# Sparse attention: both halves of head 2 weighed on ScalarE and summed on GpSimd, and the projections' rows normalised on ScalarE

## The diff under test

In `attention_select`, `STEPS` goes from 5 to 6. Unit 5 (the second half of head 2) is now multiplied on ScalarE and added on GpSimd, after unit 4 and like it behind the two cuts; VectorE adds units 6 and 7 alone. In `attention_project`, VectorE makes one small tile `shift = -mean * rstd`, and ScalarE normalises rows as `x * rstd + shift`, 128 rows in an instruction, in place of VectorE's subtract and multiply. The first two quarters are normalised ahead of ScalarE's copy of the weights, the others between two copies of index queries.

```diff
+        shift = s.sb("shift", [P, TILES])
...
+        shift_ready = s.sem("shift_ready")
...  VectorE of attention_project
-            def normalize(u, h):
-                dve.wait_ge(transposed.sem, transposed.free(u))
-                for t in range(TPG):
-                    last = nc.vector.tensor_scalar(zs[:, h, t:t + 1, :], btiles(x, b, u, t, 1), bcol(mean, b, u, t),
-                                                   bcol(rstd, b, u, t), ALU.subtract, ALU.mult)
-                last.then_inc(normalized.sem, 1)
...
                 sum_parts(u, 1, kt)
-                if ahead > 1:
-                    normalize(u + 2, h)
                 queries_low(u, h, 3)
                 keys_low(u, h)
 
-            for h in range(2):
-                normalize(h, h)
+            nc.vector.scalar_tensor_tensor(shift[:, :], mean[:, :], -1.0, rstd[:, :], ALU.mult, ALU.mult).then_inc(shift_ready, 1)
             low(0, 0)
...  ScalarE of attention_project
-            nc.scalar.activation(w_high[:, :], w["qk_iqk"], ACT.Copy).then_inc(w_high_kept, 1)
+
+            def normalize(u, h):
+                act.wait_ge(transposed.sem, transposed.free(u))
+                for t in range(TPG):
+                    col = b * BTILES + TPG * u + t
+                    last = nc.scalar.activation(zs[:, h, t, :], x[:, col, :], ACT.Identity, bias=shift[:, col:col + 1],
+                                                scale=rstd[:, col:col + 1])
+                last.then_inc(normalized.sem, 1)
...
-            def turn(u, h, ahead):
+            act.wait_ge(shift_ready, 1)
+            for h in range(2):
+                normalize(h, h)
+            nc.scalar.activation(w_high[:, :], w["qk_iqk"], ACT.Copy).then_inc(w_high_kept, 1)
+            copies(0, 0)
+            for u in range(QUARTERS):
+                h = u % 2
                 for n in range(2):
                     keep_index(u, h, n)
-                if ahead > 0:
+                if u + 1 < QUARTERS:
                     copies(u + 1, 1 - h)
-                for n in range(2, NI):
+                keep_index(u, h, 2)
+                if u + 2 < QUARTERS:
+                    normalize(u + 2, h)
+                for n in range(3, NI):
                     keep_index(u, h, n)
-
-            copies(0, 0)
-            in_turns(act, turn)
...  attention_select
-    STEPS = 5
+    STEPS = 6
...  ScalarE of attention_select, in the loop and ahead of it
-                    weigh(n + 1, 2, (0,))
+                    weigh(n + 1, 2)
...
-            weigh(0, 2, (0,))
+            weigh(0, 2)
```

## The program it belongs to

```python
def _layernorm(x, axis=-1, eps=1e-05):
    m = jnp.mean(x, axis=axis, keepdims=True)
    v = jnp.var(x, axis=axis, keepdims=True)
    return (x - m) / jnp.sqrt(v + eps)
...
def _L1_attn_ref(x, w_qkv, b_qkv, w_o, b_o, w_iq, b_iq, w_ik, b_ik, w_iw, b_iw):
    ...
    head_scores = jax.nn.relu(jnp.einsum('bqhd,bkd->bhqk', iq, ik))
    index_scores = jnp.einsum('bhqk,bqh->bqk', head_scores, iw)
    k = min(TOP_K, S)
    _, top_idx = jax.lax.top_k(index_scores, k)
    mask = jnp.zeros((B, S, S), dtype=bool)
    mask = mask.at[jnp.arange(B)[:, None, None], jnp.arange(S)[None, :, None], top_idx].set(True)
    attn_bias = jnp.where(mask, 0.0, -jnp.inf)
    logits = jnp.einsum('bqd,bkd->bqk', Q, K) * scale + attn_bias
    attn = jax.nn.softmax(logits, axis=-1)
    attn_out = jnp.einsum('bqk,bkd->bqd', attn, V)
    return attn_out @ w_o.T + b_o
...
x = x + _L1_attn_ref(_layernorm(x, axis=-1), ...)
```

## Where the time went without the edit

| what | value |
|---|---|
| time of three runs, median (lowest to highest) | 2142.36 us (2138.5 to 2145.4) |
| time of the profiled execution | 2140.86 us |
| its span | 2139.1 us |
| VectorE busy | 1538.2 us (72%) |
| TensorE matmuls busy | 1556.8 us (73%) |
| ScalarE busy | 1120.6 us (52%) |
| GpSimd busy | 960.4 us (45%) |

### One profiled run, no edit

One profiled execution on the slowest core, in us unless ns is written; L12 is line 12 of the kernel. 1 busy time (PEld: TensorE's weight loads), 2 busy tenths in 40 slices (PEclk: granted clock), 3 DMA queues, 4 the chain that ended last, 5 costly groups with the idle time before them and its releaser, 6 DMA issues. The chain is left out here.

```text
span 2139.1 us, 27460 instructions
## 1 busy us (share of the span) xinstructions
PE 1556.8 (73%) x6887; PEld 1096.0 (51%) x6887; DVE 1538.2 (72%) x4023; ACT 1120.6 (52%) x1695; POOL 960.4 (45%) x772
## 2 busy tenths in 40 slices
PE   3878973757857699276727799997779959977582
PEld 3357761324523477145515566665556636654451
DVE  6326867585631578466976799998659999976777
ACT  2415652562323466133633889886358849853254
POOL 1655770050037377321111877774147747732021
PEclk9979996978769799695958899999879979998586
DMA  7322316000001232200010000000000000000001
GB/s 288 122 64 85 101 62 254 8 0 0 0 23 52 82 104 81 96 1 0 0 39 1 1 0 0 0 0 1 1 1 0 0 0 0 0 1 1 1 1 39
DMA packets 39524, 80.76 MB, mean 38 GB/s; under 512 B 13328, under 2 KB 21520, under 8 KB 38800
## 3 DMA queue, kind: packets, MB, share of 16 engines
q1 hardware_dynamic: 29072, 56.61, 7.5%
q0 software_dynamic: 9216, 19.02, 2.7%
q10 hardware_dynamic: 1152, 4.19, 0.5%
HBM read 39.64 MB, written 40.14 MB: 37 GB/s over the span
## 5 line engine op out<-in xcount | busy, mean ns | idle before, releaser
L2613 PE MATMUL ea_p_s<-e_ikt,ea_iqs 128*128 128x512 f32 x1024 | 298.6, 436 | 33.6 <-ACT ea_relu L2691 25.8
L2691 ACT ACTIVATE ea_relu<-ea_p_s 128x1024 f32<-128x1024 f32 x256 | 249.8, 1030 | 74.6 <-PE ea_p_s L2613 74.6
L2556 POOL TENSOR_TENSOR ea_score<-ea_relu,ea_score 128x1024 f32<-128x1024 f32 x96 | 227.8, 2388 | 63.7 <-DVE ea_prob L2815 48.5
L2613 PEld LDWEIGHTS ea_p_s<-e_ikt,ea_iqs 128*128 128x128 f32 x1024 | 193.2, 196 | 117.6 <-issue 38.8
L2698 ACT ACTIVATE ea_relu<-ea_relu,ea_early_weights 128x1024 f32<-128x1024 f32 x160 | 181.0, 1159 | 6.1 <-POOL ea_early_weights L2542 6.1
L2556 POOL TENSOR_TENSOR ea_score<-ea_relu,e_tiebreak 128x1024 f32<-128x1024 f32 x64 | 151.9, 2377 | 70.1 <-DVE ea_score L2768 40.9
L2795 DVE MAX8 ea_cand<-ea_score 128x8 f32<-128x64 f32 x1024 | 177.7, 255 | 0.0
L2768 DVE SCALAR_TENSOR_TENSOR ea_score<-ea_relu,e_iw,ea_score 128x1024 f32<-128x1024 f32 x96 | 124.5, 1350 | 48.9 <-POOL ea_score L2556 40.9
L2634 PE MATMUL ea_p_l<-ea_probt,e_v 128*128 128x128 f32 x1024 | 124.1, 280 | 6.7 <-ACT ea_probt L2710 6.7
L2634 PEld LDWEIGHTS ea_p_l<-ea_probt,e_v 128*128 128x128 f32 x1024 | 118.9, 195 | 13.1 <-ACT ea_probt L2710 13.1
L2619 PE MATMUL ea_p_l<-e_kt,ea_qs 128*128 128x512 f32 x256 | 121.3, 597 | 2.5 <-DVE g_x L2863 2.5
(11 more groups left out here) (710 smaller groups left out, 4222.4 us busy)
## 6 DMA issues: line engine op xcount, KB each, us to landing
x_slots<-early_zeros SPq DMA_DIRECT2D x16, 650.0 KB, 7.4
y_rows<-early_zeros SPq DMA_DIRECT2D x16, 512.0 KB, 11.5
ae_rows<-x_slots SPq DMA_DIRECT2D x8, 650.0 KB, 5.5
ce_rows<-x_slots SPq DMA_DIRECT2D x8, 650.0 KB, 5.4
ae_weights<-w_top SPq DMA_DIRECT2D x16, 256.0 KB, 3.0
ce_weights<-w_top SPq DMA_DIRECT2D x16, 256.0 KB, 3.0
g_x<-x SPq DMA_DIRECT2D x4, 512.0 KB, 6.0
af_w1t<-w1t_top SPq DMA_DIRECT2D x1, 2048.0 KB, 8.7
```

Of the source, the lines that this page charges most:

```text
L2556: nc.gpsimd.tensor_tensor(part, relu[:, k, :], part if k >= HALVES else tiebreak[:, side(k)], ALU.add)\
L2613: last = nc.tensor.matmul(p_s[:, k % 2, c * GROUP:(c + 1) * GROUP], iqs[:, h, :], ikt[:, part, at:at + GROUP], start=(part == 0), stop=(pa ...
L2691: nc.scalar.activation(relu[:, k, :], p_s[:, k % 2, :], ACT.Relu).then_inc(rectified.sem, 1)
```

## Timing with the edit

Change in run time: +1.9%.

The changed kernel took 2183.05 us (median of four runs, 2181.19 to 2185.78) against 2143.88 us for the kernel before beside it. The ratio is 1.019 with a 95% interval of 1.0171 to 1.021: 1.9% slower, about 39 us. The profiled execution has a span of 2182.3 us against 2139.1.

A forecast was written before the change was run, and what follows sets the result against it. The prediction took VectorE in `attention_select` as the limit: about +0.5 us a tile (+16 over 32) and +1 at each batch's start, less some 3 us from the projections, gave 2157 us, range 2138 to 2176.

The forecast's parts named there:

- Slower, 2157 us, range 2138 to 2176: Whole kernel: predicted time 2157 us, range 2138 to 2176; chances slower 0.78, within 0.3% 0.13, faster 0.09.
- In attention_select VectorE is the limit: Selection tiles: VectorE, busy 36.66 of 38 us, bounds 19 us a tile through its cuts, late adds and MAX8s.
- the 41 us of adds: Selection's late adds: one VectorE add of about 1.29 us less a tile, 41 us over 32, if nothing replaced it.
- The new sum shuts VectorE's add out: Late adds: unit 6's add stands until GpSimd's unit 5 sum ends; two adds end 0.9 us later, 0.5 in other tiles.
- That is about +0.5 us a tile, +16 over 32.: Selection tiles: later VectorE adds, less the saved hold-up, cost about 0.5 us a tile, 16 us over 32.
- the slow copy (1.19 us among the adds): Late adds: GpSimd's 128x3 copy taking 1.19 us was cited as a sign that GpSimd and VectorE shut each other out.
- A later MAX8 misses the hold-up behind GpSimd's last sum: Selection, after the adds: a later MAX8 avoids a short hold-up behind GpSimd's last sum, saving some 0.2 us.
- About +1 us at each batch's start: Start of each batch: the change was to cost an extra 1 us there.
- ScalarE has the room for its added pass: Selection tiles: ScalarE has 2 us idle a tile for its added 1.1 us.
- The projections give back 3 us: Projections: normalisation of 1.11 us leaves VectorE in two quarters a batch and the opening shortens, some 3 us in all.

## Review

### Why the prediction was wrong

The main cause of the 39 us: GpSimd's copy of the next tile's head weights (128x3) ended 7.45 us after VectorE's cuts of the scores, where it had ended 3.1 to 4.1 us after them, because it stood behind the new sum of unit 5 and between VectorE's stretched adds. ScalarE, in the loop with TensorE that sets the time of a tile, stood 1.83 us for it, and a tile went from 19.02 to 20.69 us. With the copy moved ahead of the sums and all else of the change kept, a tile took 19.52 us and the kernel 2151.77 in place of 2183.05; with the copy made late in the kernel before and nothing else changed, a tile took 20.2 us on average and the kernel 2174.34 against 2144.64.

What is left with the copy moved, 0.50 us a tile, is the later end of VectorE's adds and the copy's own 0.2 us. With the projections' part of the change alone the kernel took 2132.72 us, so the sixth unit on GpSimd costs some 19 us even with its copy in the better place.

Point by point:

- **Slower, 2157 us, range 2138 to 2176.** The direction was right. The measured 2183.05 us lies above the range.
- **"In attention_select VectorE is the limit: it is busy 36.66 of 38 us."** This step failed. With GpSimd's sum of unit 5 cut to 8 columns, so that VectorE had two adds in place of three and nothing stood in their way, tiles still took 19.02 us. Part of VectorE's busy time was standing: a flag instruction of 128x1 took 0.21 us free and up to 1.1 us in the kernel before, until GpSimd's sum ended. The limit was the loop of ScalarE and TensorE: the exponentials started 1.0 us after VectorE had the logits ready for them, before the change and after it. So the 41 us of adds were never to be had, with or without contention.
- **The new sum shuts VectorE's add out, and the two adds end 7.4 us after the cuts, 0.9 us later than before.** Right: they ended 7.41 us after the cuts. The first add was 3.27 us long, from 1314.10 to 1317.37 of the trace after, until 1.08 us after GpSimd's sum of unit 5 (1313.89 to 1316.29) ended. The Trainium skill, SBUF — State Buffer, "SBUF: two separate sides", has the rule for it: a VectorE instruction with two SBUF inputs and a GpSimd instruction that reads SBUF take one port pair for a whole instruction, and the other blocks. The traces agree: 3.27 us against 1.28 alone.
- **"That is about +0.5 us a tile, +16 over 32."** This is the term that was mis-sized: it measured 1.67 us in a steady tile, 46.6 us over the 30 steps. The prediction followed VectorE's adds into the next MAX8s and put what GpSimd does after unit 5 at nothing: the copy of the head weights, and ScalarE's wait of 1.83 us for it. It had quoted the slow copy (1.19 us among the adds) as a sign of contention and did not ask who waits for it. For VectorE's own chain the 0.5 us was near: with the copy moved ahead of the sums a tile took 0.50 us more than before, 0.2 of it the copy's.
- **A later MAX8 misses the hold-up behind GpSimd's last sum, worth 0.2 us.** Wrong in sign: that sum came later too, since it waits for ScalarE, and the instruction held up, VectorE's flag of 128x1, grew from 0.83 and 0.38 us in two tiles to 1.60 and 1.64. Only with the copy moved ahead of the sums did the hold-up go (0.21 us).
- **About +1 us at each batch's start.** Right: the stretches to the first cuts of the two batches are 1.4 and 1.0 us longer in the changed kernel than with the projections' part alone.
- **ScalarE has the room for its added pass.** Right: with the pass made in full and only 8 columns of unit 5 summed, a tile took 19.02 us.
- **The projections give back 3 us.** Too small: 6.8 us in the layer with that part alone, 5.6 in the changed kernel's own stretches with the first tiles' loss in them.

### What to carry to other kernels

When work moves to another engine, list what stands behind it in that engine's queue, and for each of those, however small, who waits: a copy that takes 0.19 us when free cost 31 us here by its place. Look for the limit in the chain of waits and not in the busy share: VectorE at 96% stood inside its instructions for a slower loop, and taking an add from it gave nothing. A helper engine's urgent small instructions belong ahead of its long ones.

### What the runs showed of the hardware

A VectorE instruction that met a GpSimd sum did not slow down in proportion; it stood until about the end of the sum. An add of 128x1024 took 3.27 us, 1.08 of them after the sum (1.28 alone), and the flag instruction of 128x1 took 1.64 us and ended 0.03 us after the sum (0.21 alone). It was the same the other way round for GpSimd's copies among VectorE's adds (1.18 us against 0.19, 1.39 against 0.40). It did not hold for every instruction. In the kernel before 32 MAX8s took 5.57 us beside GpSimd's sums and 5.47 in the first batch's last tile, where no sum runs; the masking passes of the logits took 1.21 and 1.28 us both beside the sum of unit 4 and in that last tile. That so much hidden standing is counted as busy time was new to me: in the changed kernel VectorE was busy 39.85 us of two tiles of 41.37, with less to do than in the 36.70 of 38.04 before.
